# Gathering 1616 tiles of messages into a ring of 64 and forming the products over (tile, block) pairs, in a two-layer graph kernel

### Which function is being tuned?

```python
def _rgcn_layer(x, W, SW, b, src, dst, rel):
    xt = jnp.einsum('nd,rde->rne', x, W)        # 8 relations x 6250 rows of 128
    msg = xt[rel, src]                          # one row per edge
    agg = jax.ops.segment_sum(msg, dst, num_segments=x.shape[0])
    return jax.nn.relu(agg + x @ SW + b)
x = _rgcn_layer(entity_emb, w1, sl1, b1, src, dst, edge_type)
x = _rgcn_layer(x, w2, sl2, b2, src, dst, edge_type)
```

### Which lines change?

The layers no longer gather the filled tiles. Their tiles are now 128 consecutive edges of all blocks in the order of size: 206,250 / 128 makes 1612, rounded up to 1616 (`TILES`), or 404 groups. A tile that crosses from one block to the next takes part in two products, so products run over (tile, block) pairs, at most 1660, in the same 1664 places and 416 steps as before. Three tables are new: the block of each pair (`pair_window`), the place of its tile in the ring (`pair_at`), and how many tile groups must have landed (`pair_need`). The gathers go into a ring of 64 tiles (16 groups) in `big`; ACT copies each pair's tile from there into one of two `msg` tiles. The later stages keep the old tiles.

```diff
+RING = 4 * SLOTS
+AHEAD = SLOTS
+TILES = -(-E // (SLOTS * G * P)) * SLOTS * G
+TILE_GROUPS = TILES // G
+LAG_GROUPS = (G - 1 + W - 1) // G
...
 def prepare
-        pool.wait_ge(s_v, START)
-        for a, v, landed in ((0, dst, s_dst_in), (1, src, s_src_in), (2, rel, s_rel_in)):
+        for to, at, ready, landed in ((packed, start_i, START, s_rows_in),
+                                      (packed2, start2_i, PAIR_TABLES, s_rows2_in)):
+            pool.wait_ge(s_v, ready)
             for c in range(KC):
                 pool.indirect_dma_start(
...
+            if k == PAIRING:
+                pe.wait_ge(s_v, PAIRED)
+            if k == PAIR_TILING:
+                pe.wait_ge(s_v, PAIR_HOT)
+            if k == PAIR_TURNING:
+                pe.wait_ge(s_v, PAIR_TABLES)
...
-                turn(target)
                 turn(penalty)
+                turn(source)
+        pe.wait_ge(s_v, TARGETED)
+        turn(target)
         pe.wait_ge(s_v, NUMBERED)
-        turn(source)
-        turn(row)
+        turn_pairs(row)
...
 class Layer, make_index
-            act.wait_ge(self.s_freed, x.at() + 1)
-            self.nc.scalar.activation(self.index[x.slot()][:, :], ...
+        if x.edge():
+            to = offsets(nc, ..., t["pair_need"], x.at() * G + 1, 1, (RING - 1) * G)[0]
+        if x.within(AHEAD, 0, TILE_GROUPS):
+            if x.within(AHEAD, RING, TILE_GROUPS):
+                act.wait_ge(self.s_landed, x.at() + (AHEAD + 1 - RING))
+            nc.scalar.activation(self.index[:, bass.ds(to, G)], ...).then_inc(self.s_index, 1)
+        if x.edge():
+            at = offsets(nc, ..., t["pair_at"], x.at() * G, G, (RING * G - 1) * D)
+            need = act.value_load(t["pair_need"][:, bass.ds(x.at() * G, 1)], ...)
+            ring_index(act, self.s_landed, need, self.passed)
+            act.wait_ge(self.s_freed, x.at() + (SLOTS - 1))
+            for j in range(G):
+                last = nc.scalar.activation(self.msg[x.slot(0, 2)][:, j, :], self.ring[:, bass.ds(at[j], D)], ACT.Copy)
+            last.then_inc(self.s_copied, 1)
 class Layer, gather
+        def landed(i, g):
+            ring_index(pool, self.s_msg[q], ..., self.passed)
+            pool.sem_inc(self.s_landed, 1)
+        def turn(i, groups):
+            for r in range(groups):
+                g = i * RING + r
+                ring_index(pool, self.s_index, g + 1, self.passed)
+                ring_index(pool, self.s_freed, g + (LAG_GROUPS + 1 + SLOTS - RING), self.passed)
+                for j in range(G):
+                    if j == G - 1 and (r or not isinstance(i, int) or i):
+                        landed(i, r - 1)
+                    pool.indirect_dma_start(self.ring[...], ...).then_inc(self.s_msg[r % SLOTS], 16)
 class Layer, sum_messages
-        pe.wait_ge(self.s_msg[q], x.turn() * (16 * G) + (16 * G + self.at[q]))
+        pe.wait_ge(self.s_copied, x.at() + 1)
 first_layer, second_layer
-    RELU, OUT = (p + SLOTS for p in (2, 4))
+    RELU, OUT = (p + 1 for p in (2, 4))
-    RELU, STD1, STD2, SCALE, OUT = (p + SLOTS for p in (2, 5, 7, 10, 12))
+    RELU, STD1, STD2, SCALE, OUT = (p + 1 for p in (2, 5, 7, 10, 12))
```

More of the change, by code:

```diff
@@ L51 @@
 JOB_REACH = 5 * SLOTS
+RING = 4 * SLOTS
[3 more added lines that the diff above has]
+LAG_GROUPS = (G - 1 + W - 1) // G
+TILE_VALUES = 5
+assert all((2 * w * SLOTS + JOB) * G >= (w + 1) * (E / P + W - (w + 1)) / W + (w + 1) + 1 for w in range(W))
+assert TILES <= K and RING > LAG_GROUPS + 1 and TILE_GROUPS % RING % SLOTS == 0
 assert all((2 * w * SLOTS + JOB) * G * W >= (w + 1) * K for w in range(W))
@@ L109, in prepare @@
     ends_t = m.sb("ends_t", [KC, P, 2])
-    rows_i = [region(a).bitcast(I32) for a in (0, 1, 2)]
+    packed = t["big"][:, 0:3 * K].bitcast(I32)
+    packed2 = m.sb("packed2", [P, 3 * K], I32)
+    pair_hot = t["slot_of"][0:W, :]
     row, source, target, penalty = (by_tile(region(a)) for a in (3, 4, 5, 6))
-    valid, key, off, first, last = (by_tile(region(a)) for a in (7, 8, 0, 3, 4))
+    valid, key, first, last = (by_tile(region(a)) for a in (7, 8, 3, 4))
+    off = by_tile(t["slot_of"][:, :])
+    source = by_tile(t["row"].bitcast(FP32))
+    one_here, one_next = (by_tile(region(a)) for a in (8, 7))
     ends = m.sb("ends", [P, KC, 2])
@@ L263, in turn, with turn_pairs @@
                                                t["ident"][:, :])
+                done.then_inc(s_tr, 1)
+                turned[0] += 1
+        def turn_pairs(rows):
+            for c0, cn in CH:
+                if turned[0] >= 2:
+                    pe.wait_ge(s_cp, turned[0] - 1)
+                for j in range(cn):
+                    c, to = c0 + j, tr_ps[turned[0] % 2][:, j * P:(j + 1) * P]
+                    done = nc.tensor.matmul(to, rows[:, c, :], one_here[:, c, :], start=True, stop=(c == KC - 1))
+                    if c < KC - 1:
+                        done = nc.tensor.matmul(to, rows[:, c + 1, :], one_next[:, c + 1, :], start=False, stop=True)
                 done.then_inc(s_tr, 1)
@@ L329, in _ @@
                     .then_inc(s_turned, 1)
-                keep("target")
                 keep("penalty")
-        keep("source")
+                keep("source")
+        keep("target")
         keep("row")
@@ new lines, in _ @@
+        link(nc.vector.tensor_copy(span[:, :], span_i[:, :]))
+        link(nc.vector.scalar_tensor_tensor(pairs[:, :], span[:, 1:2], 1.0, span[:, 0:1], ALU.add, ALU.subtract))
+        nc.vector.scalar_tensor_tensor(pairs[:, :], edges_in, 0.0, pairs[:, :], ALU.is_gt, ALU.mult).then_inc(s_v, 1)
+        link(nc.vector.tensor_tensor(pval[:, 0:1], wend[:, 0:1], edge_first, ALU.subtract))
+        link(nc.vector.tensor_copy(pval[:, 2:4], wend[:, :]))
+        link(nc.vector.tensor_copy(pval[:, 4:5], wval[:, 2:3]))
@@ new lines, in _ @@
+        link(nc.vector.tensor_scalar(pair_end[:, :], rank[:, 1:2], W - 1.0, float(K * P), ALU.is_equal, ALU.mult))
+        v.wait_ge(s_v, PAIRED)
+        link(nc.vector.tensor_tensor(pair_end[:, :], pair_end[:, :], pairs[:, :], ALU.add))
+        v.wait_ge(s_pe, PAIR_FIRSTS)
+        link(nc.vector.tensor_copy(pair_first[:, :], cnt_ps[0:W, 6:7]))
+        link(nc.vector.tensor_tensor(pair_end[:, :], pair_end[:, :], pair_first[:, :], ALU.add))
+        link(nc.vector.tensor_tensor(pval[:, 1:2], span[:, 0:1], pair_first[:, :], ALU.subtract))
@@ new lines, in _ @@
+        link(nc.vector.scalar_tensor_tensor(pval[:, 0:1], pval[:, 1:2], float(P), pval[:, 0:1], ALU.mult, ALU.add))
+        link(nc.vector.tensor_scalar(started, tile_no, pair_first[:, 0:1], None, ALU.is_ge))
+        nc.vector.scalar_tensor_tensor(pair_hot, tile_no, pair_end[:, 0:1], started, ALU.is_lt, ALU.mult)\
+            .then_inc(s_v, 1)
+        v.wait_ge(s_pe, OF_PAIRS)
+        link(nc.vector.tensor_copy(pair_val[:, :, :], cnt_ps[:, 180:180 + TILE_VALUES * KC]
+                                   .rearrange("p (c v) -> p c v", v=TILE_VALUES)))
@@ new lines, in _ @@
+        link(nc.vector.tensor_tensor(lead2[:, :], pair_val[:, :, 2], raw2[:, :], ALU.subtract))
+        link(nc.vector.tensor_tensor(until2[:, :], pair_val[:, :, 3], raw2[:, :], ALU.subtract))
+        for c in range(KC):
+            link(nc.vector.tensor_scalar(here2[:, c:c + 1], tile2[:, c:c + 1], -float(c * P), None, ALU.add))
+        link(nc.vector.tensor_scalar(next2[:, :], here2[:, :], float(P), None, ALU.add))
+        v.wait_ge(s_pool, NEED_CONST)
+        v.wait_ge(s_turned, 2)
+        link(nc.vector.tensor_scalar(at_tile[:, :], both2_t[0:KC, :], RING * G - 1, 7,
+                                     ALU.bitwise_and, ALU.arith_shift_left))
@@ L409, in _ @@
         link(nc.vector.memset(goes_on, 0.0))
-        srow, drow, trow = (by_tile(r) for r in (rows_i[1], rows_i[0], rows_i[2]))
-        v.wait_ge(s_dst_in, KC * 16)
-        link(nc.vector.tensor_copy(key, drow))
+        by_word = lambda a: a.rearrange("p (c e w) -> p c e w", e=P, w=3)
+        v.wait_ge(s_rows_in, KC * 16)
+        link(nc.vector.tensor_copy(key, by_word(packed)[:, :, :, 1]))
+        link(nc.vector.tensor_copy(source, by_word(packed)[:, :, :, 0]))
         link(nc.vector.tensor_tensor(target, key, over_edges(tval[:, :, 2]), ALU.subtract))
@@ L560, in __init__ @@
         self.xt = xt.rearrange("n (r e) -> (n r) e", r=R)
[L561 to L562 removed]
+        self.index = m.sb("index", [P, RING * G], I32)
+        self.ring = t["big"][:, 0:RING * G * D]
+        self.msg = [m.sb(f"msg{h}", [P, G, D]) for h in range(2)]
+        self.s_landed, self.s_copied = m.sem("a_landed"), m.sem("a_copied")
         self.hot = [m.sb(f"hot{h}", [P, G, P]) for h in range(2)]
@@ L2097, in build @@
         }
+        t["window"], t["pair_window"], t["pair_at"], t["pair_need"] = (t["tables"][a:a + 1, :] for a in range(4))
         t["first_edge"] = t["spare"][0:1, 0:K]
```

151 lines of the change are left out of this document (108 added, 43 removed).

### What did one profiled run look like?

The page is one execution under the profiler, slowest core; times in us unless marked ns, Lnnn a source line. Parts: engine busy times, 40 slices in busy tenths (PEclk is TensorE's granted clock), DMA queues, the critical chain, the costliest instruction groups (busy, mean ns, idle before and its releaser), DMA issues. The chain is left out here.

```text
span 8909.1 us, 173261 instructions
## 1 busy us (share of the span) xinstructions
PE 6496.4 (73%) x29604; PEld 5143.9 (58%) x29605; DVE 5915.5 (66%) x18026; ACT 2570.5 (29%) x6876; POOL 6442.4 (72%) x6759
## 2 busy tenths in 40 slices
PE   6555555555788888888788888988745666676667
PEld 4433333333555555555677888878635666666655
DVE  4444444444566666666688888888854777767767
ACT  3111111111011111111355555555433333333322
POOL 6777777776777777777677777777657777777752
PEclk7566666666555555555555555555556777777778
DMA  5222222222222222222455555555435666666653
GB/s 200 61 66 66 66 65 65 66 65 64 54 62 63 62 62 62 62 62 63 102 138 137 138 137 137 137 137 136 126 76 126 155 154 152 156 154 154 154 139 77
DMA packets 1031683, 926.16 MB, mean 104 GB/s; under 512 B 210913, under 2 KB 911477, under 8 KB 1031495
## 3 DMA queue, kind: packets, MB, share of 16 engines
q0 software_dynamic: 214496, 443.25, 18.3%
q1 hardware_dynamic: 627671, 341.67, 15.2%
q10 hardware_dynamic: 189400, 139.98, 7.8%
HBM read 734.34 MB, written 192.49 MB: 104 GB/s over the span
## 5 line engine op out<-in xcount | busy, mean ns | idle before, releaser
L599 PE MATMUL stage_ps_agg<-stage_hot,stage_msg 128*128 128x128 f32 x6656 | 1587.2, 414 | 1223.2 <-DMA stage_msg<-xt,stage_index 899.9
L599 PEld LDWEIGHTS stage_ps_agg<-stage_hot,stage_msg 128*128 128x128 f32 x6656 | 1377.2, 307 | 1520.8 <-issue 667.9
L1175 POOL DMA_INDIRECT big<-q,stage_index x1664 | 1582.8, 951 | 547.4 <-issue 489.4
L1637 POOL DMA_INDIRECT slots<-big,stage_index x1664 | 1604.1, 964 | 510.8 <-issue 450.8
L588 POOL DMA_INDIRECT stage_msg<-xt_next,stage_index x1664 | 1570.2, 944 | 531.2 <-issue 522.7
L588 POOL DMA_INDIRECT stage_msg<-xt,stage_index x1664 | 1570.0, 943 | 530.4 <-issue 487.4
L631 DVE TENSOR_TENSOR big<-big,stage_ps_agg 128x128 f32 x3328 | 951.9, 286 | 1350.9 <-PE stage_ps_agg L599 989.8
L577 ACT ACTIVATE stage_index<-big 128x4 int32 (+1 forms) x832 | 170.3, 205 | 3606.7 <-PE stage_ps_agg L599 3526.2
L1674 PE MATMUL stage_ps_val<-nodes_a,big 128*128 x3328 | 673.0, 367 | 660.7 <-ACT big L1600 648.7
L1674 PEld LDWEIGHTS stage_ps_val<-nodes_a,big 128*128 128x128 f32 x3328 | 592.2, 267 | 723.4 <-issue 722.9
L1690 PE MATMUL stage_ps_sums<-stage_hot,big 128*128 128x128 f32 x4160 | 752.8, 344 | 109.9 <-DVE big L1810 103.5
(11 more groups left out here) (306 smaller groups left out, 9517.4 us busy)
## 6 DMA issues: line engine op xcount, KB each, us to landing
big<-slots SPq DMA_DIRECT2D x1976, 66.0 KB
big<-in_edge_attr_dram SPq DMA_DIRECT2D x1664, 64.0 KB
stage_trow<-targets ACTq DMA_DIRECT2D x830, 128.0 KB
stage_msg<-xt,stage_index POOLq DMA_INDIRECT x1664
stage_msg<-xt_next,stage_index POOLq DMA_INDIRECT x1664
big<-q,stage_index POOLq DMA_INDIRECT x1664
slots<-big,stage_index POOLq DMA_INDIRECT x1664
xt_next<-stage_xo SPq DMA_DIRECT2D x98, 256.0 KB
```

Of the source, the lines that this page charges most:

```text
L599: last = self.nc.tensor.matmul(self.ps[h][:, j, :], self.msg[q][:, j, :], self.hot[h][:, j, :], start=True, stop=True)
L1175: pool.indirect_dma_start(qrow[q][:, j * D:(j + 1) * D], None, d["q"], bass.IndirectOffsetOnAxis(ap=index[q][:, j:j + 1], axis=0))\
L1637: pool.indirect_dma_start(d["slots"], bass.IndirectOffsetOnAxis(ap=index[q][:, j:j + 1], axis=0), total[q][:, j, :], None).then_inc(s_sc[q ...
```

### How long did it take before?

| | us |
|---|---|
| median of 3 runs | 8914.34 (8913.09 to 8928.91) |
| the profiled execution, its own time | 8911.15 |
| its span, first to last instruction | 8909.1 |
| `prepare`, up to the first gather of layer 1 | 120.6 |
| layer 1, first gather to first gather of layer 2 | 2101.2 |
| layer 2, first gather to first gather of `score` | 2117.3 |

### Faster or slower?

Change in run time: -0.58%.

The changed kernel takes 8864.99 us (median of 5, 8861.68 to 8866.59) against 8913.09 us for the kernel before on the same chip (5 runs, 8911.17 to 8928.91): a ratio of 0.9942, 95% interval 0.9928 to 0.9957. It is faster, by 48 us where 70 were forecast, and inside the stated range. The profiled executions have spans of 8909.1 and 8864.5 us, 44.6 apart; that difference can be taken stage by stage.

The account below looks back on a forecast made before the run. The prediction took POOL's gather stream as the bound of both layers. Its terms, -119.8 + 30 + 15.6 + 2.8 + 1 = -70.4 us, took the profiled 8911.15 to 8840.7; with 3.2 for the median, 8844 us, range 8815 to 8925.

Parts of the forecast that it names:

- The mechanism: Both layers: POOL's gather stream is the bound at 1.248 us per gather; 48 fewer per layer give -119.8 us.
- oddments: In the layers: register work and shifted phases of the jobs, put at +1 us.
- prepare, +30 forecast: Setup before the first gather: longer serial chains, DVE's above all, add 30 us, all in the open.
- The five strided casts: DVE in prepare: casts reading every third word taken at 1.03 us; at the two-input price, 4.3 us more.
- Start of layer 1, +15.6 forecast: Two new waits at the start of layer 1 stall the gather stream by 15.6 us together, once.
- The first gap: Start of layer 1: POOL holds group 1's fourth gather until group 0 has landed, +7.0 us.
- The second: Start of layer 1: the clearing behind the fourth step's copies delays product 2, for which group 5 waits, +8.6 us.
- The ends of the layers, +1.4 forecast for each: ACT's four copies, 1.24 us, lengthen the way from last landing to last product: 1.4 us per layer, +2.8.
- ACT by the sum of its work: In the layers: ACT's step needs 3.4 us, or 4.7 at worst, and fits in the gathers' 4.85.
- My third rival: Layer 2 is bound by products on DVE or PE and gains nothing: 8904 us, no change; chance 0.10.
- Behind the layers, 0 forecast: Stages after the layers, scatter included: the sum had no term for them, so no change in time.
- The landing wait, 0 forecast: POOL's fourth gather of each group waits for the group before to land; 1.55 us spare, so no cost.

Follow-up runs that it names:

- all_tiles: The changed kernel with the 48 filler gathers per layer back (1664 gathers in 416 groups): 8996.79 us, ratio 1.0089 to the kernel before.
- before_slots_first: The kernel before with the DRAM table slots allocated ahead of the other tables, same instructions: 8913.11 us, ratio 1.0002.
- prepare_fitted: The changed kernel with DVE's mask work moved ahead of a wait, PE's small products and the wait for MARKED earlier in prepare: 8844.91 us, ratio 0.9922.
- clear_first: The changed kernel with ACT's clearing of nodes_b ahead of its first message copies instead of behind the fourth step's: 8867.03 us, ratio 0.9941.
- xpad_late: The changed kernel with the copy into xpad cut into 16 pieces, one sent behind each of 16 later steps: 8864.65 us, ratio 0.9938.
- double_copies: The changed kernel with ACT also copying each group's four tiles into a buffer that nobody reads: 9105.04 us, ratio 1.0216.
- slots_first: The changed kernel with the DRAM table slots allocated ahead of the other tables, same instructions: 8866.44 us, ratio 0.9947.
- combined_2: The changed kernel with prepare_fitted, clear_first, xpad_late, other rows for the last group, counts copied before messages, and the source list an input again: 8829.94 us, ratio 0.9905.

### Why was the prediction right, and where its sizes were off?

**The mechanism** held. POOL's stream is the bound of both layers, a gather costs 1.248 us with or without the ring, and 96 fewer are worth 119.8 us: the layers together lost 99.9 us with their start and end costs counted, where 101.4 less 1 of oddments was forecast, and `all_tiles` gave it back. The closeness of these two sums is partly luck, for the terms in them were off both ways, by 2 to 4 us each: the start of layer 1 was cheaper, its end dearer, and the oddments were 3.4 us for 1, of which 2.4 are in layer 2's stream.

**prepare, +30 forecast, +35.8 measured.** In the profiled execution the term is off in three places that partly cancel. DVE came to L511 7.9 us late, because PE was late with its small products: I took 3.7 us for each of PE's steps, but two of them took 5.30 and 6.06 us at a lowered clock, the 13 pair products 3.70 us instead of 3.22, and one step waited 2.4 us for its rows. The five strided casts took 1.31 to 1.33 us, not 1.03: 1.4 us. Against that, `turn_pairs` with ACT's last copy was 3.0 us cheaper. Its pairs of products start 0.43 us apart, just as forecast, as long as the granted clock is 0.50, and 0.22 apart once it is 0.98. 7.9 + 1.4 - 3.0 = 6.3, near the 5.8 measured.

Some 4.6 us of the 7.9 are the lowered clock of this execution, and others have other delays. The eight other traces with the same `prepare` have their first gather at 152.3 to 154.9 instead of 156.4, and the second trace of the kernel before (`before_slots_first`) has it at 118.0 instead of 120.6. So as a property of the kernel the term lies between 32 and 38 us: the forecast was too low by 2 to 8, and the split above holds for this execution alone. The forecast had no term for the clock or for late rows. That the length of `prepare` lies in the open is shown by `prepare_fitted`.

On the casts the Trainium skill (VectorE: DVE Perf Modes, What auto-detection actually checks) gives a one-input operation the doubled rate when its source and destination are in SBUF and their outermost sizes are both even or equal; a step of one is not among the conditions. The trace after has 1.33 us for a cast with a step of three words, beside 1.03 without a step and 1.89 for two inputs. It agrees only in part: the stride does not bring the two-input price, but it is not free.

**Start of layer 1, +15.6 forecast, some +12 measured.** The first gap was 6.4 us for 7.0. The second rests on an error in reading the code, which stands in the text ahead of the prediction as well: the wait lets group g start when g - 3 products are done, the groups 0 to g - 4. So product 2 holds group 6, not group 5. Product 2 ended at 196.35, 39.9 us after the first gather; I had 39.8. But the gather that it holds was due 5 us later than I said, and the gap was 4.4 and not 8.6; 0.8 followed at group 8. So the chain up to product 2 was right to 0.1 us, and the group that it holds was one off. `clear_first` and `xpad_late` each took away just its own gap.

**The ends of the layers, +1.4 forecast for each; +3.7 and +1.4 measured.** The four copies take 0.91 us, not 1.24. New are some 2 us for the last landing, whose 512 indices are one row (with other rows the ends take 27.4 us for 28.9 and 40.5 for 42.5), and in layer 1 the products that run behind. In layer 2 the agreement is therefore luck: without the repeated row its end is 0.6 us shorter than before the change (41.1), where 1.4 longer was forecast. I had not asked what the last tiles contain.

**The loop in layer 1: right by luck.** I held PE against the gathers' pace in layer 2 only, the denser, and ACT by the sum of its work. The change makes a loop in layer 1 that neither view has. ACT's step x + 2 begins with copies that wait for product x; the counts stand behind them, and PE's count product of step x, ahead of product x + 1, waits for those counts. `double_copies` puts the loop at 4.7 of 4.85 us: by this estimate, some 0.2 us more on any of its links and layer 1 would have been bound there. My third rival named layer 2 for this; the danger was in layer 1.

**Behind the layers, 0 forecast, +19.5 measured.** 16.9 us are the writes in `scatter`, 0.969 for 0.958 us each. It is a property of the kernel: all twelve traces of the changed kernel and its variants show 0.969 or 0.970, both of the kernel before 0.958. Equal in both programs are the instruction with its semaphore, the on-chip addresses of index and data, and the offset of `slots` among the DRAM tables; the order of the tables and the number of inputs are ruled out by `slots_first`, `before_slots_first` and `combined_2`. What is left (the program's code around it, other semaphores, the address at which the tables begin in DRAM) was not tried, and the cause stays open. With these 17 us the forecast for the span would have been 9 us off rather than 26.

**The landing wait, 0 forecast, 0 measured.** The estimate of its spare time was tested from the other side: by the same sum the second gather is due 1.55 us after the end of the group before and released at 2.49, 0.94 late, and the kernel lost 0.94 us per group.

### What carries over to other kernels?

Where one stream sets the pace, its items can be counted and priced from two rows. The rest of a forecast is what stands ahead of the stream, in it and behind it. A wait added to such a stream costs what its release comes too late for the item's due time; work out due time and release for each place where the wait could stand. And a sum of an engine's work is not a bound: where two engines wait for each other within a step, follow the loop through both, and double a link of it to learn the spare. Last, take a second trace of each kernel before explaining the last few microseconds of a stage: here one execution's lowered clock was worth 4.6 us inside `prepare`.

### What did the hardware show that was not expected?

- Indirect reads that all go to one row could be used 4.55 us after the last gather's end, others within 2.4; in `all_tiles`, with 12 such groups behind a landing wait, most cost 1 to 3 us.
- A copy of 3.2 MB from DRAM to DRAM, sent off beside the first gathers, made their first group ready for use 14.6 us after the first gather instead of 6.5.
- The same eight products of `prepare` take 3.60 us at a granted clock of 1.00 and 6.06 at 0.58, and whether the clock is lowered there differs between executions of one kernel.
- The same indirect write of 128 rows of 528 bytes takes 0.958 us in one program and 0.969 in another (medians of 1664; the shortest, 0.954 and 0.965, differ as much), for a reason that was not found.
- A cast on DVE with a step of three words in its source takes 1.33 us for 1664 columns, without it 1.03.
- Four copies of 128 columns on ACT take 0.91 us together: each is 0.29 long, and they start 0.20 apart.
